# Attention value products with the values as the stationary operand, transposed back two units later

**Profiler page.** The page is one execution under the profiler, slowest core; times in us unless marked ns, Lnnn a source line. Parts: engine busy times, 40 slices in busy tenths (PEclk is TensorE's granted clock), DMA queues, the critical chain, the costliest instruction groups (busy, mean ns, idle before and its releaser), DMA issues.

```text
span 376.7 us, 16975 instructions
## 1 busy us (share of the span) xinstructions
PE 362.5 (96%) x6686; PEld 311.9 (83%) x6686; DVE 300.6 (80%) x925; ACT 218.6 (58%) x358; POOL 228.6 (61%) x304
## 2 busy tenths in 40 slices
PE   7987999999999999999999999989999999999995
PEld 6966888888888888888888888867898889989895
DVE  7787898898898988988889888787476667667566
ACT  3335656566546565566466655744967466575770
POOL 5658274856757658567586582555877756565242
PEclk9999999999999999999999999999999999999999
DMA  7553232342242323422423202200001020010112
GB/s 182 141 141 81 50 88 65 89 108 57 70 115 47 89 56 83 111 55 70 106 51 94 57 18 46 53 10 3 2 13 45 28 57 28 28 56 28 57 30 84
DMA packets 56503, 24.42 MB, mean 65 GB/s; under 512 B 28752, under 2 KB 54288, under 8 KB 56464
## 3 DMA queue, kind: packets, MB, share of 16 engines
q1 hardware_dynamic: 55072, 23.41, 24.5%
q10 hardware_dynamic: 1392, 0.46, 0.6%
HBM read 11.27 MB, written 4.19 MB: 41 GB/s over the span
## 4 chain that ended last, share of the span: by engine, by line
PE 77%; DVE 9%; issue 3%; POOL 2%; ACT 1%; DVEq 1%; POOLq 0%
PE ps_o L958 16%; PE ps_o L1113 14%; PE ps_s L920 9%; PE ps_q L941 7%; PE ps_q L897 7%; PE ps_s L905 3%; PE ps_q L886 3%; DVE nmax L661 2%; PE ps_q L1127 2%; PE ps_s L977 2%; PE ps_s L978 2%; PE ps_q L977 2%; PE ps_q L978 2%; PE ps_q L946 2%; PE ps_s L928 2%
## 5 line engine op out<-in xcount | busy, mean ns | idle before, releaser
L472 ACT ACTIVATE prob<-ps_q,exp_sb 128x512 f32<-128x512 f32 x128 | 92.5, 774 | 89.7 <-PE ps_q L946 81.2
L661 DVE TENSOR_REDUCE nmax<-ps_s 128x8 f32<-128x512 f32 x128 | 82.2, 685 | 7.0 <-PE ps_s L920 3.8
L958 PE MATMUL ps_o<-v_b,prob 128*64 128x54 f32 x2048 | 79.5, 226 | 0.0
L958 PEld LDWEIGHTS ps_o<-v_b,prob 128*64 128x64 f32 x2048 | 67.3, 137 | 12.8 <-issue 2.9
L1113 PE MATMUL ps_o<-wdT,h 128*128 128x128 f32 x480 | 57.7, 278 | 0.6 <-DVE ctx_in L842 0.6
L1113 PEld LDWEIGHTS ps_o<-wdT,h 128*128 128x128 f32 x480 | 54.9, 192 | 1.1 <-issue 0.6
L920 PE MATMUL ps_s<-km,qm 128*128 128x256 f32 x256 | 51.6, 316 | 1.5 <-DVE nmax L661 0.6
L346 POOL TENSOR_TENSOR X<-X,attn 128x256 f32 (+1 forms) x32 | 23.3, 729 | 48.9 <-DVE attn L685 48.6
L920 PEld LDWEIGHTS ps_s<-km,qm 128*128 128x128 f32 x256 | 35.6, 188 | 16.5 <-DVE v_b L652 7.7
L941 PE MATMUL ps_q<-qm,km 32*64 32x256 f32 x1024 | 43.1, 391 | 1.3 <-DVE nmaxT L676 1.0
L415 POOL TENSOR_TENSOR rt<-mean_sq,half_exp 128x4 f32<-128x4 f32 x16 | 28.1, 1754 | 21.2 <-DVE mean_sq L809 21.2
(11 more groups left out here) (138 smaller groups left out, 702.5 us busy)
## 6 DMA issues: line engine op xcount, KB each, us to landing
X<-in_x SPq DMA_DIRECT2D x16, 256.0 KB, 3.1
ctx_in<-in_ctx SPq DMA_DIRECT2D x16, 256.0 KB, 3.3
qm<-q SPq DMA_DIRECT2D x64, 64.0 KB, 2.1
km<-k SPq DMA_DIRECT2D x61, 64.0 KB, 2.0
out<-ctx_in SPq DMA_DIRECT2D x15, 256.0 KB, 2.3
mask_rep<-in_mask_BxS_ik SPq DMA_DIRECT2D x32, 64.0 KB, 3.1
wu_in<-in_L_ffn_w_up SPq DMA_DIRECT2D x1, 256.0 KB, 5.2
wd_in<-in_L_ffn_w_down SPq DMA_DIRECT2D x1, 256.0 KB, 5.9
```

Of the source, the lines that this page charges most:

```text
L472: act.activation(prob[:, b].rearrange("p n s -> p (n s)"), ps_q[:, 512 * b:512 * b + 512], ACT.Exp, scale=cols[:, 0:1], bias=cols[:, 1:2]) ...
L661: dve.tensor_reduce(nmax[:, :, :, a], ps_s[:, 512 * (a % 2):512 * (a % 2) + 512].rearrange("p (h b s) -> p h b s", h=2, b=UB), AX.X, ALU.m ...
L958: last = pe.matmul(ps_o[64 * b:64 * b + 64, 512 * pair + 64 * n:512 * pair + 64 * n + VW], prob[:, pair * 2 + b, n, :], v_b[parity][:, at: ...
```

**Starting point.**

| | before |
|---|---|
| median of 3 runs | 377.65 us (377.57 to 378.17) |
| the profiled execution: time, span | 378.44 us, 376.7 us |
| PE busy | 362.5 us (96%) |
| VectorE (DVE) busy | 300.6 us (80%) |
| GpSimd (POOL) busy | 228.6 us (61%) |
| ScalarE (ACT) busy | 218.6 us (58%) |
| granted TensorE clock | 0.999 of full speed |
| PE in the chain of work that ended last | 77% |

**Reference program.**

```python
q, k, v = ln(x) @ Wq.T + bq, ctx @ Wk.T + bk, ctx @ Wv.T + bv   # 16 heads of 8
score = einsum('bhqd,bhkd->bhqk', q, k) + where(mask == 0, -1e10, 0)
out = einsum('bhqk,bhkd->bhqd', softmax(score), v)
x = x + tanh(g_xattn) * out
n = ln(x)
u = ternary_linear(n, w_up)            # x / rms(x), weights in {-1, 0, 1}
x = x + tanh(g_ffn) * ternary_linear(gelu(u), w_down)
```

**Patch.**

- In the value products `v_b` is stationary (18 columns) and 64 columns of `prob` move. Four heads write to rows 0, 32, 64 and 96 of `ps_o`. The result has the features on the partitions.
- ScalarE copies it to `oT_sb` (between the second and third exponentials of the next unit), and four transposes of TensorE bring it back to a second bank of `ps_o`. VectorE normalises a unit in one go.
- The values are stored to `v_b` by ScalarE as a plain copy. The value bias is added to `X` by GpSimd. The bias of k is added by VectorE from group 2 on.
- The statistics and norm factors of the feed-forward input are taken one group later, right behind the residuals.
- In the head the order of projections, memsets and stores changes and TensorE has fewer filler matmuls; in the tail the last residuals and norm factors stand elsewhere.

```diff
-            def weighted_values(g, parity, unit, pair, ns=range(8)):
-                e = g * 2 * UP + unit * UP + pair
-                pe.wait_ge(s_prob, e * 2 + 2)
-                need(pe, s_attn, e - 1)
-                for n in ns:
-                    for b in range(2):
-                        at = (unit * UB + pair * 2 + b) * HP * 2 * VC + n * 2 * VC
-                        last = pe.matmul(ps_o[64 * b:64 * b + 64, 512 * pair + 64 * n:512 * pair + 64 * n + VW],
-                                         prob[:, pair * 2 + b, n, :], v_b[parity][:, at:at + VW], start=True, stop=True)
-                if ns[-1] == HP - 1:
+            def weighted_values(g, parity, unit, batches):
+                u = g * 2 + unit
+                pe.wait_ge(s_prob, u * UB + batches[-1] + 1)
+                if 0 in batches:
+                    need(pe, s_oT, u)
+                for b in batches:
+                    for n in range(HP):
+                        at, row, col = ((unit * UB + b) * HP + n) * 2 * VC, VP * (n % 4), TOK // 2 * (b // 2) + P * (n // 4) + S * (b % 2)
+                        last = pe.matmul(ps_o[row:row + 2 * VC, col:col + S], v_b[parity][:, at:at + 2 * VC], prob[:, b, n, :],
+                                         start=True, stop=True)
+                if batches[-1] % 2 == 1:
                     last.then_inc(s_pv_ps, 1)
+            def values_back(u):
+                pe.wait_ge(s_oT, u + 1)
+                need(pe, s_attn, u)
+                for t in range(UP):
+                    for half in range(2):
+                        last = pe.transpose(ps_o[:, TOK + 2 * P * t + P * half:TOK + 2 * P * t + P * half + P],
+                                            oT_sb[:, 2 * P * t + P * half:2 * P * t + P * half + P], ident[:, :])
+                last.then_inc(s_o_ps, 1)
...
+            def spread_v(g, parity, half):      # ScalarE; before: VectorE, with the bias added
+                for c in range(2):
+                    rows = slice(64 * c, 64 * c + 64)
+                    last = act.copy(v_b[parity][rows, at:at + UB * HP * 2 * VC].rearrange("p (m c e) -> p m c e", c=2, e=VC)[:, :, c, 0:D],
+                                    bank[rows, 0:UB * HP * D].rearrange("p (m d) -> p m d", d=D))
+            def copy_values(u):
+                act.wait_ge(s_pv_ps, u * UP + UP)
+                need(act, s_o_ps, u)
+                act.copy(oT_sb[:, :], ps_o[:, 0:TOK]).then_inc(s_oT, 1)
...
+            def bias_values(g):                 # GpSimd
+                pool.tensor_tensor(X[:, bass.ds(g * GP, GP), :], X[:, bass.ds(g * GP, GP), :],
+                                   bv_row[:, :].unsqueeze(1).to_broadcast([P, GP, P]), ALU.add).then_inc(s_xb, 1)
...
+            def bias_k(g, parity):              # VectorE
+                dve.tensor_tensor(k32[:, :, :, :].rearrange("p u a s -> p a u s"),
+                                  ps_m[:, TOK:2 * TOK].rearrange("p (a u s) -> p a u s", a=HQ, u=UP),
+                                  b_c[:, 1, :].unsqueeze(2).unsqueeze(3).to_broadcast([P, HQ, UP, 64]), ALU.add).then_inc(s_k32, 1)
...
                 key_scores(g, parity, 1, 1)
                 if known(g, 1, GROUPS):
-                    weighted_values(g - 1, 1 - parity, 1, 1)
+                    weighted_values(g - 1, 1 - parity, 1, (2, 3))
                 key_scores(g, parity, 1, 2)
+                if known(g, 1, GROUPS):
+                    values_back(g * 2 - 2)
                 key_scores(g, parity, 1, 3)
```

More of the change, by code:

```diff
@@ L55, in program @@
     VC = D + 1
-    VW = 3 * 2 * VC
+    VP = 32
     BG = 2 * GP
@@ L139, in program @@
         km = [sb(f"km{i}", [P, UB, UP, HQ, 64], F32R) for i in range(2)]
-        v_b = [sb(f"v_b{i}", [P, BG * HP * 2 * VC + VW]) for i in range(2)]
+        v_b = [sb(f"v_b{i}", [P, BG * HP * 2 * VC]) for i in range(2)]
         exp_sb = [sb(f"exp_sb{i}", [P, BG, 2]) for i in range(2)]
@@ L145, in program @@
         prob = sb("prob", [P, UB, HP, S])
+        oT_sb = sb("oT_sb", [P, TOK])
         rden = [sb(f"rden{i}", [P, UP, HP, 2]) for i in range(2)]
@@ L320, in layer_norm @@
                                    ln_rs[:, :].unsqueeze(2).to_broadcast([P, GP, P]), ALU.mult).then_inc(s_xn, 1)
+            def bias_values(g):
+                if isinstance(g, int) and g == 0:
+                    pool.wait_ge(s_bvrow, 1)
+                pool.tensor_tensor(X[:, bass.ds(g * GP, GP), :], X[:, bass.ds(g * GP, GP), :],
+                                   bv_row[:, :].unsqueeze(1).to_broadcast([P, GP, P]), ALU.add).then_inc(s_xb, 1)
             def key_columns(g, parity):
@@ L334, in mix_keys @@
                                    own_all[:, bass.ds(g * GP, GP)].unsqueeze(2).to_broadcast([P, GP, S]), ALU.mult).then_inc(s_mix_own, 1)
+            def mix_keys(g, parity):
+                if isinstance(g, int) and g == 1:
+                    pool.wait_ge(s_xn, 2)
+                else:
+                    own_keys(g)
                 need(pool, s_cT_ps, g - 1)
@@ L342, in mix_keys, with residual @@
                 pool.wait_ge(s_mix, g + 1)
-            def residual(u, buf):
-                pool.wait_ge(s_attn, u * UP + UP)
+            def residual(u, buf, g):
+                pool.wait_ge(s_attn, u + 1)
+                pool.wait_ge(s_xb, g + 1)
                 pool.tensor_tensor(X[:, bass.ds(u * UP, UP), :], X[:, bass.ds(u * UP, UP), :],
@@ L353, in _ @@
             layer_norm(0, 0)
+            own_keys(1)
             layer_norm(1, 1)
@@ L356, in _ @@
             mix_keys(1, 1)
-            key_columns(0, 0)
             pool.memset(qm[1][:, :, :, :, :].bitcast(F32), 0.0).then_inc(s_zero[1], 1)
             pool.memset(km[1][:, :, :, :, :].bitcast(F32), 0.0).then_inc(s_zero[1], 1)
+            key_columns(0, 0)
             layer_norm(2, 0)
             mix_keys(2, 0)
+            for g in range(3):
+                bias_values(g)
             def ffn_scalars(g, parity):
@@ L390, in step @@
             def step(g, parity):
-                if known(g, 1, GROUPS):
-                    residual(g * 2 - 1, 1)
+                if known(g, 2, GROUPS):
+                    residual(g * 2 - 4, 0, g - 2)
+                    residual(g * 2 - 3, 1, g - 2)
+                if known(g, 3, GROUPS):
+                    ffn_scalars(g - 3, 1 - parity)
                 if known(g, 0, GROUPS - 3):
@@ L397, in step @@
                     key_columns(g + 1, 1 - parity)
+                if known(g, 0, GROUPS - 3):
+                    bias_values(g + 3)
                 if isinstance(g, int) and g == GROUPS - 2:
@@ L400, in step @@
                     ffn_norm(1, 1)
-                residual(g * 2, 0)
                 if isinstance(g, int) and g == GROUPS - 1:
                     ffn_norm(3, 1)
-                elif known(g, 1, GROUPS):
-                    ffn_scalars(g - 1, 1 - parity)
                 if isinstance(g, int) and g == GROUPS - 2:
                     ffn_norm(2, 0)
-            groups(pool, step, GROUPS, tail=4)
+            groups(pool, step, GROUPS, head=4, tail=4)
             def ffn_root(g):
@@ L421, in ffn_step @@
                     ffn_norm(i + 4, parity)
[L422 to L428, removed]
+                if isinstance(i, int) and i in (0, 3, 5):
+                    late = GROUPS - 3 + (0, 3, 5).index(i)
+                    ffn_scalars(late, late % 2)
+            for u in range(GROUPS * 2 - 4, GROUPS * 2):
+                residual(u, u % 2, u // 2)
+            groups(pool, ffn_step, GROUPS + 2, head=6, tail=6)
         @block.scalar
@@ L440, in _ @@
                 act.dma_start(b_in[:, i, :], bias.rearrange("(a r) -> r a", a=HQ)).then_inc(d_b, 16)
-            for c in range(2):
-                act.dma_start(bv_in[64 * c:64 * c + 64, :, :],
-                              bv.rearrange("(c n d) -> c n d", c=2, n=HP)[c].partition_broadcast(64)).then_inc(d_bv, 16)
+            act.dma_start(bv_in[:, :], bv.partition_broadcast(P)).then_inc(d_bv, 16)
             def evacuate_transposed(g, parity):
@@ L453, in add_bias @@
             def add_bias(g, parity):
-                for i, (ready, d, to, done) in enumerate(((s_q_ps, d_qm, q32, s_q32), (s_k_ps, d_km, k32, s_k32))):
+                both = ((s_q_ps, d_qm, q32, s_q32), (s_k_ps, d_km, k32, s_k32))
+                for i, (ready, d, to, done) in enumerate(both if isinstance(g, int) and g < 2 else both[:1]):
                     act.wait_ge(ready, g + 1)
@@ L462, in add_bias @@
                     last.then_inc(done, 1)
+            def spread_v(g, parity, half):
+                act.wait_ge(s_v_ps, g * 2 + half + 1)
+                if isinstance(g, int) and g < 2 and half == 0:
+                    act.wait_ge(s_vones, g + 1)
+                need(act, s_pv_ps, g * 4 - 8 + half * 2 + 2)
+                at = half * UB * HP * 2 * VC
+                bank = ps_s[:, 512:1024] if isinstance(g, int) and g == 0 and half == 1 else ps_s[:, 0:512]
+                for c in range(2):
```

(117 more changed lines are left out.)

55 lines of the change are left out of this document (21 added, 34 removed).

**Forecast.** TensorE was taken to bound the steady attention part, busy 149.56 of 150 us. Terms of -14 us (TensorE work), +4 us (new waits) and -0.5 us (shorter head) gave about 367 us, 8 times in 10 between 360.5 and 374.5.

**Effect.** New time over old: 1.0172, so slower.

The changed kernel took 384.44 us, median of 4 runs (383.92 to 385.21), the kernel before 377.76 us (377.57 to 378.17). The ratio is 1.0172, with a 95% interval of 1.0153 to 1.0191: slower by 6.7 us.

What follows compares the result with a forecast made beforehand.

Steps and rivals of the forecast that it cites:

- The feed-forward part stays as it is: Feed-forward part: no change in its time from the new kernel; a shorter head was counted separately at perhaps 0.5 us.
- The value products on TensorE: Attention part: 0.86 us a unit saved on products, transposes cost 0.44 us; net about 0.45 us a unit, 14 us over 32.
- The way to the other side that I had named: Attention part: narrow-weight products no faster than projections' 1.08 us, transposes on top, end near 390 us; chance of slower 0.12.
- VectorE stays below the new pitch: Attention part: VectorE loses value stores, 0.9 us a unit, regains half a bias add, stays below about 7 us a unit.
- The size of the new waits: Attention part: 4 us of new waits, as ScalarE's copy amid the exponentials delays next query scores and transposes.

**Why the prediction was wrong.**

The prediction was 367 us, faster by 10.8 us; the kernel took 384.44 us, slower by 6.7 us.

**The main cause.** The change moves the statistics and norm factors of the feed-forward input one group later, so three chains of small GpSimd operations (3.5 to 4.1 us each) and not two fall into the feed-forward part. They hold back VectorE's mean squares and GpSimd's roots, on which the output scaling hangs, while TensorE, relieved in the attention part, comes to the feed-forward part 3.8 us earlier. TensorE waited for finished output 3.5, 1.4 and 1.9 us, where it had waited 0.6 us, and behind two of the waits its matmuls ran at the lower clock (6.41 and 5.44 us for 3.84). That part grew from 99.95 to 110.53 us. With the chain of one group alone moved ahead of the last residuals the kernel took 377.6 us; with no late chain (two groups' factors and VectorE's late statistics left out) it took 373.7 us, and that part 99.4 us.

**"The feed-forward part stays as it is": wrong, and this step turned the sign.** I read it from its matmuls, which do not change. I did not follow the norm factors, though the diff showed three late calls in the place of two and the profile before already had a 0.57 us wait for finished output. It was short of slack, not free. Before, the first output group was ready at 281.1 us and TensorE came to the next down projections at 283.69 us. After, TensorE was ready at 279.97 us and the output at 283.3 us. A gain ahead of this part could only be kept if the scaling of the output came earlier as well.

**The value products on TensorE: right.** I took 0.65 us for half a unit's products and 0.44 us for the transposes; they measured 0.62 and 0.36 us. Over twelve groups TensorE was busy for 166.06 us after and 179.82 us before, 1.15 us less a group or 0.57 us a unit, where I had 0.45 us. One row was misread: the 1.08 us that I gave for 32 records of the projections is the length of their row, while from their start to the next work's it is 0.90 us (130.64 to 131.54 us before). My 0.65 us lies below either. The way to the other side that I had named, products no faster than the projections and an end near 390 us, did not happen.

**"VectorE stays below the new pitch": true of the mean, wrong where it mattered.** VectorE was busy for 13.4 of the 14.90 us of a group, but late at two places for which TensorE waits. It was to lose 0.9 us a unit and to get half a bias add. Its busy time over twelve groups was 159.62 us before and 160.96 us after. In the whole run the split of the maxima and the variance of the feed-forward input took 40.2 us where they had taken 19.7 us, and with 9.5 us for the bias of k this uses up the 29.1 us of the value stores. Where TensorE was freed it waited for VectorE: over twelve groups the starts of the key scores give 14.90 us a group (63.53 to 242.31 us) against 15.10 us before (67.37 to 248.62 us). TensorE's 13.8 us less work in these groups became about 2.5 us. It waited 6.7 us for maxima and 4.8 us for their split. The second is for the most part contention: VectorE's small operations on SBUF data were held for up to 1.1 us by a GpSimd operation that ran beside them. With the new bias add on GpSimd cut to one element, the split of the maxima fell from 476 to 249 ns, TensorE's waits for it from 4.8 to 0.7 us, and the kernel took 381.1 us, 3.4 us less.

**The size of the new waits: 4 us, too small.** TensorE's idle time in these twelve groups alone rose from 1.4 to 12.7 us. Its saving of about 18 us over 16 groups (1.15 us a group) gave 3.8 us up to the first down projection. ScalarE's copy in the middle of the exponentials, on which I had put these waits, held TensorE for 0.8 us in the whole run, and none of its listed waits in these twelve groups is for it.

**What stays open.** What makes the maxima late, 6.7 us of waits in twelve groups and 7.3 us without the bias add, was not tested. Argued from the trace: in the two groups from 35.64 to 63.53 us, most of it ahead of the feed-forward statistics in the loop, a group took 13.95 us with TensorE busy for 27.66 of 27.89 us. At that pace, by my estimate, twelve groups would take 11.4 us less than they did. Later, with about 2.4 us of statistics and variance ahead of the maxima in every second unit, units took 8.04 and 6.70 us in turn, TensorE busy for 7.16 and 6.70 us of them. So these statistics, and the place of the variance ahead of the maxima, are the likely cause; this is not shown. No kernel without them was run.

**What to carry to other kernels.**

When an engine that was full gets relief, look for the engine that is full next in every stage, and count its small operations at the time they take beside the other engines, not alone. Follow whatever a change makes later into the next stage, and remember that the relieved engine comes to that stage earlier. A chain of 3.5 us on an idle-looking engine can stop the main one for as long, and the lower clock behind the stop can cost nearly as much again.

**What the runs showed of the hardware.**

- A VectorE operation of 8 to 32 elements a partition on SBUF data took 0.17 to 0.19 us alone and up to 1.3 us beside a GpSimd tensor_tensor; in the two cases looked at closely (1.06 and 1.18 us) it ended within 0.05 us of that one's end. The split's cast, with one SBUF input, was held too (415 ns in the mean, 218 ns before, 257 ns with the bias add cut). VectorE's reductions from PSUM kept their time (685 ns before, 689 ns after). It goes the other way as well: a normalisation on GpSimd that takes 1.04 us took 2.05 us once beside VectorE's sums of squares.
- A wait of 3.52 us cost 2.57 us more in slow matmuls, one of 1.87 us cost 1.60 us, and one of 1.41 us nothing; in the kernel with group 13's factors moved ahead of the last residuals, a wait of 1.40 us cost 1.60 us, and in the one with the bias add cut a wait of 3.52 us cost 1.60 us. The length of the wait alone did not decide it. The Trainium skill (TensorE: Matmul & The Clock Gate, Part 1: The HAM clock gate) describes an idle state at 1.2 GHz and a busy one at 2.4 GHz; the granted clock of 0.56 behind the first wait and of 1.00 later agrees.
- Matmuls with 18 stationary and 64 moving float32 columns, four blocks side by side, took 0.62 us for 32 records; with 64 stationary and 54 moving columns, two side by side, they took 1.08 us.
